# Attention inside a four-layer kernel: three buffers for q, k, V and shift rows, loads two head groups ahead, head groups written out without a loop

## The edit

q, k, V and the shift rows get three buffers instead of two. At the start, quads 0 and 1 are loaded; during quad g, after its second shift rows, quad g + 2 is loaded, with V in the same call. The tiles ahead are spread from job 3 on, while VectorE's normalisation of the quad before stays at job 6. The loop becomes eight quads written out, with constants in every wait, and the ring of score banks is counted through over all quads. The later stage's weights are loaded in quad 6, and no longer in quad 7.

```diff
-    FROM, TO = 7, 46
-    TOP_0 = Z + 8 * 16
+    FROM, TO, NORM_AT = 3, 46, 6
+    NQ, QUADS = 3, NHG * B
     ROW_JOBS = (N_LOW, len(TILES) + 1)
+    RING = len(TILES) + len(ROW_JOBS)
...
-        q = s.sb("q", [K_ALL, B, HG, L])
-        kT = s.sb("kT", [K_ALL, B, HG, L])
-        v_rows = s.sb("v_rows", [P, B, NQT, P])
+        q = s.sb("q", [K_ALL, NQ, HG, L])
+        kT = s.sb("kT", [K_ALL, NQ, HG, L])
+        v_rows = s.sb("v_rows", [P, NQ, NQT, P])
...
-        shift_rows = s.sb("shift_rows", [2 * HG, B, NCH, CH])
+        shift_rows = s.sb("shift_rows", [2 * HG, NQ, NCH, CH])
...
-            quad(0, 0, None, (0, 1))
-            with eng.Fori(0, NHG - 1) as c:
-                quad(c, 1, (c, 0), (c + 1, 0))
-                quad(c + 1, 0, (c, 1), (c + 1, 1))
-            quad(NHG - 1, 1, (NHG - 1, 0), None)
+        def slot(g):
+
+            return g % NQ, g // NQ + 1
...
+        def bank(g, r):
+
+            return (g * RING + r) % NA
...
+            def load(g):
+                c, b = g // B, g % B
+                n_buf, part = slot(g)[0], slice(b * L, (b + 1) * L)
+
+                if g >= NQ:
+                    sp.wait_ge(s_full, Z + (g - NQ + 1) * JOBS)
...
+                if g >= NQ:
+                    sp.wait_ge(pv_ok, Z + (g - NQ + 1) * len(STEPS) * 2)
+                sp.dma_start(v_rows[:, n_buf, :, :], a["s_v"][part, c * P:(c + 1) * P].rearrange(
+                    "(t p) n -> p t n", p=P)).then_inc(v_in[n_buf], 16)
...
+            def quad(g):
+                place_rows(g, 1)
+                if g + 2 < QUADS:
+                    load(g + 2)
+                elif g + 2 == QUADS:
                     for w, name in late_weights:
                         sp.dma_start(w[:, :, :], a[name].rearrange("(k p) n -> p k n", p=P)).then_inc(w_in, 16)
-                if before:
-                    store(*before)
-                if after:
-                    place_rows(*after, 0)
+                if g > 0:
+                    store(g - 1)
+                if g + 1 < QUADS:
+                    place_rows(g + 1, 0)
...
-            load(0, 0)
-            load_v(0, 0)
-            place_rows(0, 0, 0)
-            over_quads(sp, quad)
-            store(NHG - 1, 1)
+            load(0)
+            load(1)
+            place_rows(0, 0)
+            for g in range(QUADS):
+                quad(g)
+            store(QUADS - 1)
...
-                    if k == FROM - 1 and before:
-                        normalise(*before, 1)
-                    if after:
+                    if k == NORM_AT and g:
+                        normalise(g - 1, 1)
+                    if g + 1 < QUADS:
```

More of the change, by code:

```diff
@@ L1295, in attend @@
         z_out = s.pool_dma_sem("z_out")
-        qk_in = [s.sems(f"qk_in{b}_", HG) for b in range(B)]
-        v_in, o_out = s.sems("v_in", B), s.sems("o_out", B)
-        shift_in = [s.sems(f"shift_in{b}_", NCH) for b in range(B)]
+        qk_in = [s.sems(f"qk_in{n}_", HG) for n in range(NQ)]
+        v_in, o_out = s.sems("v_in", NQ), s.sems("o_out", B)
+        shift_in = [s.sems(f"shift_in{n}_", NCH) for n in range(NQ)]
         block = s.block()
@@ L1304, in span @@
             return max(0, k * P - half * CH), CH
-        def over_quads(eng, quad):
-            quad(0, 0, None, (0, 1))
-            with eng.Fori(0, NHG - 1) as c:
-                quad(c, 1, (c, 0), (c + 1, 0))
-                quad(c + 1, 0, (c, 1), (c + 1, 1))
-            quad(NHG - 1, 1, (NHG - 1, 0), None)
+        def slot(g):
+            return g % NQ, g // NQ + 1
         width = [CH - span(k // HG)[0] for k in range(JOBS)]
@@ L1324, in ring @@
             return j + (j >= N_LOW)
+        def bank(g, r):
+            return (g * RING + r) % NA
         @block.sync
         def _(sp):
-            def load(c, b):
-                part = slice(b * L, (b + 1) * L)
+            def load(g):
[3 more added lines that the diff above has]
+                    sp.wait_ge(s_full, Z + (g - NQ + 1) * JOBS)
                 for h in range(HG):
@@ L1332, in load @@
                         for n, which in enumerate(parts):
[L1333 to L1338, removed]
@@ L1340, in place_rows @@
-            def place_rows(c, b, half):
-                s.hold(sp, rows_ok, Z + (c * B + b) * NCH + half + 1)
-                for h in range(HG):
[L1344 to L1349, removed]
-                             oT[:, b, :]).then_inc(o_out[b], 16)
@@ L1352, in quad @@
-            def quad(c, b, before, after):
-                g = c * B + b
-                place_rows(c, b, 1)
-                if after:
[L1357 to L1362, removed]
+                            sp.dma_start(dst[n * HD:(n + 1) * HD, n_buf, h, :],
+                                         a[name][c, which, h * HD:(h + 1) * HD, part]).then_inc(qk_in[n_buf][h], 16)
@@ new lines, in load, with place_rows @@
+                if g >= NQ:
+                    sp.wait_ge(pv_ok, Z + (g - NQ + 1) * len(STEPS) * 2)
+                sp.dma_start(v_rows[:, n_buf, :, :], a["s_v"][part, c * P:(c + 1) * P].rearrange(
+                    "(t p) n -> p t n", p=P)).then_inc(v_in[n_buf], 16)
+            def place_rows(g, half):
+                n_buf = slot(g)[0]
+                sp.wait_ge(rows_ok, Z + g * NCH + half + 1)
+                for h in range(HG):
+                    sp.dma_start(q[K_ROWS:K_ALL, n_buf, h, half * CH:(half + 1) * CH],
+                                 shift_rows[2 * h:2 * h + 2, n_buf, half, :]).then_inc(shift_in[n_buf][half], 16)
@@ L1363, in quad, with store @@
+            def store(g):
+                c, b = g // B, g % B
+                sp.wait_ge(norm_ok, Z + NO + (g + 1) * NCH)
+                sp.dma_start(a["s_o"].rearrange("(r x) d -> r (x d)", x=T // D)[c * P:(c + 1) * P, b * L:(b + 1) * L],
+                             oT[:, b, :]).then_inc(o_out[b], 16)
+            def quad(g):
[3 more added lines that the diff above has]
+                elif g + 2 == QUADS:
                     for w, name in late_weights:
@@ L1400, in ring_free, with tile, turn_rows @@
             def ring_free(g, r):
[L1402 to L1408, removed]
-                else:
-                    pe.wait_ge(rows_ok, Z + g * NCH)
-            def tile(c, b, j):
+                if g * RING + r < NA:
+                    return
+                g, r = divmod(g * RING + r - NA, RING)
+                if r in ROW_JOBS:
+                    pe.wait_ge(rows_ok, Z + g * NCH + ROW_JOBS.index(r) + 1)
+                else:
+                    pe.wait_ge(top_ok, Z + g * len(TILES) + r - (r > N_LOW) + 1)
+            def tile(g, j):
                 h, t, part = TILES[j]
+                n_buf, loads = slot(g)
                 if j < N_LOW and t == 0:
-                    pe.wait_ge(qk_in[b][h], Z + (c + 1) * 6 * 16)
-                ring_free(c * B + b, ring(j))
+                    pe.wait_ge(qk_in[n_buf][h], Z + loads * 6 * 16)
+                ring_free(g, ring(j))
                 k = part * CH
                 n = min(CH, (t + 1) * P - k)
[L1419 to L1424, removed]
+                nc.tensor.matmul(ps_a[:, bank(g, ring(j)), 0:n], q[0:K_ROWS, n_buf, h, t * P:(t + 1) * P].bitcast(F32R),
+                                 kT[0:K_ROWS, n_buf, h, k:k + n].bitcast(F32R), start=True, stop=True).then_inc(a_full, 1)
+            def turn_rows(g, half):
                 r = ROW_JOBS[half]
@@ L1428, in turn_rows, with score @@
                 for t in range(TT):
-                    last = nc.tensor.transpose(ps_a[0:2 * HG, r % NA, t * P:(t + 1) * P],
+                    last = nc.tensor.transpose(ps_a[0:2 * HG, bank(g, r), t * P:(t + 1) * P],
                                                shift[:, half, t, :, :].rearrange("p h n -> p (h n)"), ident[:, :])
                 last.then_inc(r_full, 1)
-            def score(c, b, k):
+            def score(g, k):
                 step, h = k // HG, k % HG
+                b = slot(g)[0]
                 half, kb = STEPS[step]
                 lo, hi = span(step)
-                pe.wait_ge(exp_ok, Z + (c * B + b) * JOBS + k + 1)
+                pe.wait_ge(exp_ok, Z + g * JOBS + k + 1)
                 on_diagonal = kb >= half * TT
@@ L1443, in score, with weigh @@
                 last.then_inc(s_full, 1)
-            def weigh(c, b, step, sums):
+            def weigh(g, step, sums):
+                b, loads = slot(g)
                 half, kb = STEPS[step]
                 lo, hi = span(step)
-                g = c * B + b
                 if kb == 0:
@@ L1451, in weigh @@
                 if step == 0:
-                    pe.wait_ge(v_in[b], Z + (c + 1) * 16)
+                    pe.wait_ge(v_in[b], Z + loads * 16)
                 pe.wait_ge(exp_ok, Z + NS + g * JOBS + (step + 1) * HG)
@@ L1455, in weigh @@
                     r = slice(h * HD, (h + 1) * HD)
-                    dst = (ps_l if sums else ps_o)[r, half, lo:hi]
+                    dst = (ps_l if sums else ps_o)[r, half % NO, lo:hi]
```

(79 more changed lines are left out.)

## What the kernel has to compute

```python
qkv = jnp.einsum('bsd,od->bso', x, w_project)
qkv = qkv.reshape(b, s, 3, NUM_HEAD, HEAD_DIM)            # b 2, s 1024, 16 heads of 32
qkv = jnp.transpose(qkv, (2, 0, 3, 1, 4))
q, k, v = (qkv[0], qkv[1], qkv[2])
att = jnp.einsum('bhqd,bhkd->bhqk', q, k) / math.sqrt(HEAD_DIM)
causal = jnp.triu(jnp.ones((s, s), dtype=bool), k=1)
att = jnp.where(causal[None, None, :, :], jnp.float32(-1000000000.0), att)
att = jax.nn.softmax(att, axis=-1)
out = jnp.einsum('bhqk,bhkd->bhqd', att, v)
```

## The kernel as it stood

| | us |
|---|---|
| time, median of 3 | 3238.14 |
| lowest, highest | 3221.98, 3238.84 |
| time of the profiled execution | 3237.15 |
| its span in the trace | 3235.4 |
| score product (line 1439): TensorE busy | 167.9 |
| row-maximum product (line 1419): TensorE busy, idle just before | 169.6, 111.2 |
| exponential (line 1517): ScalarE busy, idle just before | 178.9, 364.4 |
| attention core, first product to last weighted sum | about 1948 to 2521 |

### One profiled run, no edit

The page is one execution under the profiler, slowest core; times in us unless marked ns, Lnnn a source line. Parts: engine busy times, 40 slices in busy tenths (PEclk is TensorE's granted clock), DMA queues, the critical chain, the costliest instruction groups (busy, mean ns, idle before and its releaser), DMA issues. The chain is left out here.

```text
span 3235.4 us, 33567 instructions
## 1 busy us (share of the span) xinstructions
PE 2385.3 (74%) x9729; PEld 1365.0 (42%) x9729; DVE 1859.0 (57%) x2341; ACT 991.3 (31%) x1419; POOL 970.1 (30%) x550
## 2 busy tenths in 40 slices
PE   7999466666666666580995986888879779439992
PEld 3444122222222222370662763333334567339992
DVE  5777599999999999755001434444444521324443
ACT  4455233233232332311110111333334221026661
POOL 1111276566666666203002001000000022133435
PEclk9999799899898998895997995788788879769996
DMA  3443677575675765447003344222232531268886
GB/s 139 154 154 142 217 224 212 178 238 167 215 216 159 227 204 182 155 156 264 21 19 144 145 181 111 96 92 92 92 98 91 206 115 41 95 213 286 276 277 241
DMA packets 245270, 528.80 MB, mean 163 GB/s; under 512 B 22725, under 2 KB 77141, under 8 KB 244533
## 3 DMA queue, kind: packets, MB, share of 16 engines
q1 hardware_dynamic: 233028, 486.23, 45.2%
q0 software_dynamic: 12144, 41.43, 3.4%
HBM read 367.75 MB, written 159.57 MB: 163 GB/s over the span
## 5 line engine op out<-in xcount | busy, mean ns | idle before, releaser
L596 POOL TENSOR_TENSOR scan_inp<-scan_du,scan_b_bc 128x1024 f32<-128x1024 f32 x256 | 601.1, 2351 | 373.8 <-DVE scan_h L611 313.2
L611 DVE TENSOR_TENSOR_SCAN scan_h<-scan_decay,scan_inp 128x1024 f32<-128x1024 f32 x256 | 582.1, 2279 | 36.5 <-POOL scan_inp L596 36.1
L673 PE MATMUL scan_ps_y<-scan_hc,scan_ident 128*128 128x512 f32 x1024 | 513.6, 625 | 76.2 <-DVE scan_y L623 76.2
L582 ACT ACTIVATE scan_decay<-scan_delta,scan_a_cur 128x1024 f32<-128x1024 f32 x256 | 286.2, 1118 | 639.6 <-DVE scan_h L611 639.6
L655 PE MATMUL scan_ps_c<-scan_cs,scan_sel 96*128 96x512 bf16 x512 | 160.5, 396 | 269.5 <-DVE scan_hc L635 236.8
L635 DVE TENSOR_TENSOR scan_hc<-scan_h,scan_ps_c 128x1024 f32<-128x1024 f32 x256 | 306.2, 1196 | 46.5 <-PE scan_ps_c L655 46.5
L673 PEld LDWEIGHTS scan_ps_y<-scan_hc,scan_ident 128*128 128x128 f32 x1024 | 203.2, 200 | 256.6 <-issue 137.3
L1517 ACT ACTIVATE att_p<-att_ps_s 128x512 f32<-128x512 f32 (+3 forms) x384 | 178.9, 489 | 364.4 <-PE att_ps_s L1442 235.3
L1419 PE MATMUL att_ps_a<-att_kT,att_q 96*128 96x512 f32 (+3 forms) x384 | 169.6, 479 | 111.2 <-DMA att_kT<-s_k 68.4
L1544 DVE CUSTOM_DVE_ANT_0 att_junk<-att_ps_a,att_mask 128x128 f32<-128x128 f32 (+3 forms) x256 | 122.7, 489 | 207.3 <-PE att_ps_a L1419 205.4
L655 PEld LDWEIGHTS scan_ps_c<-scan_cs,scan_sel 96*128 96x128 bf16 x512 | 34.3, 100 | 478.1 <-DVE scan_hc L635 422.1
(11 more groups left out here) (298 smaller groups left out, 4521.1 us busy)
## 6 DMA issues: line engine op xcount, KB each, us to landing
scan_b_bc<-s_b SPq DMA_DIRECT2D x256, 512.0 KB, 10.5
s_xs<-att_zeros POOLq DMA_DIRECT2D x31, 512.0 KB, 4.7
moe_xs<-s_xs SPq DMA_DIRECT2D x31, 512.0 KB, 5.7
moe_wgu<-in_wg SPq DMA_DIRECT2D x31, 512.0 KB, 4.2
moe_wgu<-in_wu SPq DMA_DIRECT2D x31, 512.0 KB, 5.1
moe_wd<-in_wd SPq DMA_DIRECT2D x31, 512.0 KB, 5.2
s_ys<-moe_y SPq DMA_DIRECT2D x31, 512.0 KB, 5.6
scan_cs<-s_c SPq DMA_DIRECT2D x48, 256.0 KB, 15.8
```

Source lines behind the costliest of these rows:

```text
L582: nc.scalar.activation(decay[:, n % RD, :], delta[:, b, :], ACT.Exp, scale=a_cur[:, b, n:n + 1]).then_inc(exp_ok, 1)
L596: nc.gpsimd.tensor_tensor(inp[:, n % R, :], du[:, b, :], b_bc[:, k, :], ALU.mult).then_inc(inp_ok, 1)
L611: nc.vector.tensor_tensor_scan(h[:, n % NH_, :], decay[:, n % RD, :], inp[:, n % R, :], 0.0, ALU.mult, ALU.add).then_inc(scan_ok, 1)
L673: last = nc.tensor.matmul(ps_y[:, half * 512:half * 512 + 512], ident[:, :], hc[:, n % R, half * 512:half * 512 + 512], start=(n == 0), st ...
```

## On the chip

Faster: a run takes 2.9% less time than it did.

| | before | after |
|---|---|---|
| time, median of 4 | 3238.27 us | 3140.40 us |
| lowest, highest | 3221.98, 3238.84 | 3137.85, 3146.91 |
| ratio after / before, 95% interval | | 0.9713 [0.9679, 0.9746] |
| score products (line 1439), first to last start | 1988.2 to 2518.7 us | 1982.8 to 2419.5 us |
| TensorE idle just before the row-maximum products (line 1419) | 111.2 us | 38.9 us |

The kernel became 97.9 us faster. Between the first and the last score product 530.5 us became 436.7: 93.8 us, nearly all of it.

The account below looks back on a forecast made before the run. TensorE was taken to set the pace, stopping once per head group for a load. 3238 - 51 (waits) - 59 (slow clock) + 7 (normalisation) was written as 3131 us, settled at 3122 us, range 3090 to 3165; faster 0.95.

Parts of the forecast that it names:

- TensorE waits for the next group's q and k, and an early load removes it.: Once per head group, TensorE waits for the next q and k: seven waits, 51.3 us, removed by loading a group earlier.
- The clock of 0.50 behind the wait is a loss besides the wait.: After each load wait TensorE runs at half clock, losing about 9 us per group; 6.5 x 9 = 59 us.
- Neither the wait nor the drop should come back; 1 us per group for the normalisation.: With some 50 us to land, the load causes no wait or clock drop; meeting normalisation at job 6 costs 7 us.
- The sum.: Whole-kernel time: 3238 - 51 - 59 + 7, written as 3131 us, then settled lower at 3122 us.
- the clock term: Half-clock stretches behind the load waits: six whole and half the first, 6.5 x 9 = 59 us saved.
- 7 us set aside for a wait at job 6: Tiles from job 3 meet VectorE's normalisation at job 6, with two score banks: 1 us per group, 7 us added.
- a count of 50 us for a whole group, against 71: Jobs per full-clock window put a whole head group at 50 us against 71, some 25 us better than the sum.
- Fetching the straight-line code could cost up to what the wait did.: Rival: each engine stalls fetching eight written-out groups, clock low, about 3260 us; chance of any slower result 0.02.

## Looking back

### Why the prediction was right, and the pause that it missed

The main cause of the 97.9 us is the load issued a whole head group earlier. With the groups written out, three buffers and the tiles spread from job 7, the kernel took 3229.4 us with loads put back to the start of the present group and 3140.4 us with loads two groups ahead: 89 us between them. The tiles' earlier start brings nothing (3140.4 us from job 3 and from job 7). The written-out groups, the third buffer and the constant waits bring about 7 to 9 us.

- **"TensorE waits for the next group's q and k, and an early load removes it."** Right. Seven waits of 51.3 us in all became none; with the late load put back they stood at 50.5 us. The Trainium skill says the same as a rule, in "DMA: Bandwidth & Descriptors", section "Rules for kernel authors": issue the DMA early, compute, and wait on its semaphore late. This case's trace agrees: 51.3 and 50.5 us of waiting with the late load, none with the early one.
- **"The clock of 0.50 behind the wait is a loss besides the wait."** Right in kind, too large in size. The prediction put it at 59 us. Of the 89 us that the early load brings, 50.5 are the wait; the other 38 or so are an estimate of what the slow clock cost, less what the next pause takes back. The 59 us took one group's 20 us of slow clock as the measure of all, and the end of that stretch lies behind a pause that an early load does not touch: in another group of the kernel before, the clock was back at 1.00 five microseconds after the load had landed, and fell again behind that pause (0.66 from 2230 to 2240 us). Filling the wait for the late load with 32 useless products per group made that kernel 25 us faster (3229.4 to 3204.2 us), so the slow clock has a price of its own. The Trainium skill, in "TensorE: Matmul & The Clock Gate", section "What's actually happening", puts it as a throttle that is the default state and that activity releases. The trace of the kernel before agrees: 0.50 behind the waits for the load, 1.00 again while TensorE works on.
- **"Neither the wait nor the drop should come back; 1 us per group for the normalisation."** This is the step that failed. The wait went, but the drop still came once per group, behind a pause of 2.8 us in each of seven groups; in one of them the clock stood at 0.57 on average from 2067 to 2075 us. The normalisation at job 6 that the prediction named shows no such pause. It is the one of the first half of the group's rows at job 19: the shifts for which TensorE waits come behind 2.4 us of normalising. This pause was no consequence of the change: in the kernel before it took 1.4 to 2.0 us in each of seven groups, partly inside the slow stretch behind the load. What was left to gain there is 34 us: with that normalisation moved to job 41 the kernel took 3106.4 us in place of 3140.4. From 2140 to 2350 us the mean granted clock was 0.80 before, 0.92 in the changed kernel and 1.00 with the normalisation moved. Putting only the tiles back to job 7 did not help (3140.4 us), since two score banks do not cover the normalisation either.
- **The sum.** Its terms, 3238 - 51 - 59 + 7, give 3135 us, not the 3131 written. That 3135 comes within some 5 us of the measured 3140.4 is partly luck: the clock term was some 21 us too large, against 7 us set aside for a wait at job 6 that does not show and 7 to 9 us of gain from the written-out groups that the sum had at nothing. From a count of 50 us for a whole group, against 71, the prediction settled lower, at 3122 us; over seven groups the difference would be 147 us, and it does not say how it came from that to 25. The count priced a group without any pause. The changed kernel's groups take 56 us (the shifts of one group start at 2066.2 us, those of the fifth after it at 2346.4), and without the pause 51.2 us (2112.5 us, and 2317.3 for the fourth after it).
- **"Fetching the straight-line code could cost up to what the wait did."** It did not: the written-out kernel with late loads took 3229.4 us, no more than the loop's 3236.7 us beside it.

### What to carry to other kernels

Where an engine's wait for a load recurs once per stage, with a slow TensorE clock behind it, count both, but ask which wait will come last in the same stage once it is gone: it hides in the slow stretch. Here it was a 2.4 us piece of VectorE's work placed ahead of what TensorE needs next, and the trace of the kernel before already had its pause, of 1.4 to 2.0 us per group. Moving that piece by 22 jobs was worth 34 us, more than a third of the 89 us that the prefetch brought. Starting TensorE's tiles four jobs earlier or later was worth nothing: the pause stayed, once as a wait for row maxima and once as one for shifts. And before a slow stretch in one group is multiplied by the number of groups, look at the others: here it lasted from about 5 to about 27 us behind the wait.

### What the hardware showed that was not expected

Work that is thrown away can pay: 224 useless products in seven waits made a kernel 25 us faster, because in five of the seven groups TensorE came out of the wait at a clock of 1.00 and not 0.50. And the pauses behind which the clock fell were short: 2.8 us in the changed kernel, 2.0 us with its tiles spread from job 7 in place of 3, where it fell for less long (0.82 and 0.84 in two windows of 5 us). With the normalisation moved, and the longest pause for the shifts at 0.5 us, it stayed at 1.00. The length of a pause did not decide alone: in the kernel with the filled waits the clock fell to 0.50 behind a rest of 1.6 us in one group and stayed at 1.00 behind 1.9 us in the next.
